# TensorE's waits ahead of small-tile products: on a semaphore instruction, or on the first product

**Trace summary.** How to read it: one execution, slowest core, us unless ns; L and a number is a source line. 1 busy time by engine, 2 the same in 40 slices (tenths; PEclk the granted TensorE clock), 3 DMA queues, 4 the chain that set the end, 5 groups by cost and what they waited for, 6 DMA issues and landing times.

```text
span 2586.3 us, 102174 instructions
## 1 busy us (share of the span) xinstructions
PE 2430.3 (94%) x44496; PEld 1880.6 (73%) x44496; DVE 1670.5 (65%) x2955; ACT 1493.0 (58%) x3237; POOL 1809.1 (70%) x1837
## 2 busy tenths in 40 slices
PE   4899999999999999999999999999999999999899
PEld 3677777777777777777777777777777777777544
DVE  6676666667766766667666666676667666765422
ACT  2765565665656656656556566665565666655211
POOL 2787777778877777788777777787777777877300
PEclk8899999999999999999999999999999999999999
DMA  3111111111111101111111101111111111111100
GB/s 112 42 29 35 38 33 25 26 42 29 37 35 37 38 17 34 33 42 29 35 38 34 26 25 42 30 37 35 38 38 20 31 33 42 29 36 27 37 27 17
DMA packets 71051, 89.94 MB, mean 35 GB/s; under 512 B 16720, under 2 KB 39376, under 8 KB 70480
## 3 DMA queue, kind: packets, MB, share of 16 engines
q1 hardware_dynamic: 70608, 83.40, 12.7%
HBM read 78.30 MB, written 5.08 MB: 32 GB/s over the span
## 4 chain that ended last, share of the span: by engine, by line
PE 62%; DVE 31%; issue 4%; ACT 1%; DMA 1%; DVEq 1%; POOL 0%; POOLq 0%; SPq 0%; ACTq 0%
PE ps_two L427 9%; DVE cacc L919 9%; PE ps_two L625 9%; DVE XW L1004 6%; PE ps_p L565 5%; DVE XW L1015 4%; PE ps_p L443 3%; PE ps_state L591 3%; PE ps_two L615 3%; PE ps_p L439 3%; PE ps_two L419 3%; DVE hT L1074 2%; PE ps_p L457 2%; DVE Vn L1034 2%; PE ps_p L573 2%
## 5 line engine op out<-in xcount | busy, mean ns | idle before, releaser
L1157 POOL TENSOR_TENSOR Sd<-St,el 128x512 f32<-128x512 f32 x192 | 201.3, 1048 | 508.7 <-ACT eg L731 410.5
L1195 POOL TENSOR_SCALAR hT<-idx_s,lutb 128x134 f32<-128x134 int32 x480 | 355.4, 743 | 27.1
L1034 DVE TENSOR_SCALAR Vn<-ps_p,bR 128x128 f32<-128x128 f32 x512 | 165.4, 349 | 265.8 <-PE ps_p L538 179.3
L807 ACT ACTIVATE Xs<-XW 64x512 f32<-64x512 f32 x320 | 201.1, 628 | 186.2 <-DVE XW L1015 177.6
L919 DVE SCALAR_TENSOR_TENSOR cacc<-ps_two,cw,cacc 128x1022 f32<-128x1022 f32 (+2 forms) x192 | 243.1, 1266 | 41.8 <-ACT cacc L705 31.4
L919 DVE SCALAR_TENSOR_TENSOR cacc<-ps_state,cw,cacc 128x1022 f32<-128x1022 f32 (+2 forms) x192 | 244.4, 1273 | 38.0 <-ACT cacc L705 24.1
L407 PE MATMUL ps_state<-xnT,w_qkv 128*128 128x256 f32 x1024 | 256.9, 394 | 5.9 <-DVEq L924 5.9
L407 PE MATMUL ps_two<-xnT,w_qkv 128*128 128x256 f32 x1024 | 255.0, 392 | 0.0
L439 PEld LDWEIGHTS ps_p<-XW,U 64*64 64x64 f32 x5120 | 170.1, 136 | 112.0 <-issue 111.7
L427 PE MATMUL ps_two<-xnT,w_z 128*128 128x512 f32 x512 | 244.9, 611 | 0.8
L439 PE MATMUL ps_p<-XW,U 64*64 64x64 f32 x5120 | 189.5, 222 | 52.4 <-DVE XW L1004 49.5
(11 more groups left out here) (165 smaller groups left out, 6248.4 us busy)
## 6 DMA issues: line engine op xcount, KB each, us to landing
qg<-g_scratch SPq DMA_DIRECT2D x64, 512.0 KB, 7.5
g_st<-g_scratch SPq DMA_DIRECT2D x64, 256.0 KB, 5.8
w_qkv<-in_wqkvz SPq DMA_DIRECT2D x16, 512.0 KB, 3.8
w_z<-in_wqkvz SPq DMA_DIRECT2D x16, 256.0 KB, 3.1
w_o<-in_wout SPq DMA_DIRECT2D x16, 256.0 KB, 2.7
idx_s<-in_idx SPq DMA_DIRECT2D x32, 67.0 KB, 1.8
fw_scratch<-looked_up SPq DMA_DIRECT2D x32, 67.0 KB, 1.7
Kg<-in_x SPq DMA_DIRECT2D x2, 1024.0 KB, 6.1
```

What stands on the lines that cost most here:

```text
L807: act.activation(Xs[(1 - a) * C:(2 - a) * C], X[a * C:(a + 1) * C, 1], ACT.Copy).then_inc(s["x_c"], 1)
L1034: dve.tensor_scalar(Vn[:, cur, b], bank[:, 0:P], bR[:, R.par, b, c:c + 1], None, ALU.mult).then_inc(done, 1)
L1157: pool.tensor_tensor(Sd[:, :, :, :], St[:, c % 2, :, :, :], el[:, R.par, :, :, c].unsqueeze(3).broadcast_to([P, BB, RATIO, P]), ALU.mult). ...
L1195: m = pool.tensor_scalar(slots[k], idx_s[:, :], float(k), lutb[:, k:k + 1], ALU.is_equal, ALU.mult)
```

**Timings so far.**

| | us |
|---|---|
| median of 3 runs | 2588.58 (2587.5 to 2590.91) |
| the profiled execution: its time, its span | 2588.13, 2586.3 |
| TensorE products busy | 2430.3 (94%) |
| TensorE weight loads busy | 1880.6 (73%) |
| VectorE busy | 1670.5 (65%) |
| ScalarE busy | 1493.0 (58%) |
| GpSimd busy | 1809.1 (70%) |
| TensorE's granted clock | 0.992 of full speed |

**Task.**

```python
T = solve_triangular(eye + M, eye, lower=True)          # 64x64 per chunk
v_c = einsum('bhnij,bhnjd->bhnid', T, v_beta)
k_cumdecay = einsum('bhnij,bhnjd->bhnid', T, k_beta * exp(g)[..., None])
def step(state, inp):
    q_i, k_i, v_i, g_i, dec_i, kcd_i = inp
    attn = einsum('bhcd,bhed->bhce', q_i, k_i) * dec_i
    v_new = v_i - einsum('bhcd,bhde->bhce', kcd_i, state)
    out_i = einsum('bhcd,bhde->bhce', q_i * exp(g_i)[..., None], state) + einsum('bhce,bhed->bhcd', attn, v_new)
    g_last = g_i[..., -1]
    state = state * exp(g_last)[..., None, None] + einsum('bhcd,bhce->bhde', k_i * exp(g_last[..., None] - g_i)[..., None], v_new)
    return state, out_i
```

**Patch.** The five places that increment `tiled` on TensorE lose that instruction, and the semaphore goes. The wait that each of them carried, the last one written ahead of the group, now sits on the group's first product. No product, order or other semaphore changes.

```diff
@@ -430,7 +430,6 @@
 
             def products(banks, first):
 
-                pe.sem_inc(s["tiled"], 1)
                 for c in range(NC):
                     for a in range(RATIO):
                         same, other = slice(a * C, (a + 1) * C), slice((1 - a) * C, (2 - a) * C)
```

More of the change, by code:

```diff
@@ L206, in build @@
                  "ba_act g_c g_dup g_tr g_sc g_out fw_c fw_st ld_fw ld_fd zeroed tap0 taps silu sq n2_c rinv_c inv_o turned scaled "
-                 "normed_o dec_pool dec_small ss_c dec_act qg_c sd_c kg_c a_c u_c xs eye_c st_c x_c o_sq ff_gu ff_gate ff_h ff_y ff_sy fin x_again stored tiled").split()
+                 "normed_o dec_pool dec_small ss_c dec_act qg_c sd_c kg_c a_c u_c xs eye_c st_c x_c o_sq ff_gu ff_gate ff_h ff_y ff_sy fin x_again stored").split()
         s = {n: sem(n) for n in names}
```

**Effect.** The kernel needs nearly the same time, 0.21% less.

| | before | after |
|---|---|---|
| median of 17 runs, us | 2589.59 (2585.7 to 2591.26) | 2584.22 (2580.11 to 2586.91) |
| ratio to before, 95% interval | | 0.9979 [0.9973, 0.9986] |
| the profiled execution's span, us | 2586.3 | 2582.9 |
| instructions in the profile | 102174 | 101565 |
| TensorE products busy, us | 2430.3 | 2431.1 |

The change is faster by 5.4 us, under a sixth of the 35 us that were forecast, and the interval lies clear of 1. In the new kernel the lines have moved up: L439 is now L438, L591 is L587, L543 is L541, L1004 is L999, L1053 is L1048.

What follows compares the result with a forecast made beforehand. Two loops were taken to alternate as the limit: the recurrence's TensorE-VectorE ring and, in the inversion's middle levels, VectorE's taps. Recurrence 1.0 us plus other groups made 1.1 us by 32 rounds, 35 us: 2553 us, between 2515 and 2597.

Steps and rivals of the forecast that it cites:

- four tiles at a time, at about 0.05 us a pass, need only 0.15 us: Recurrence, sixteen products of Kd with Vn: estimated own time between first and last start, against 0.40 us seen.
- The 0.2 us a step, and the 1.0 us a round made of it: Recurrence: second batch's group and St 0.2 us earlier; three steps a round in full, four about half, 1.0 us.
- That the semaphore instruction waits for earlier products to end: Recurrence: the second batch's group starts only when the first's products have fully ended, explaining the other 0.25 us.
- The other groups 0.1 to 0.2 us a round together: Groups outside those seven recurrence steps, mostly following full-array products: those on the path gain this much together.
- What a change of tiling costs: Other groups, mostly behind full-array products: the change of tiling leaves part of the gap; no separate size given.
- That shorter TensorE groups buy nothing in the middle levels: Middle levels of the inversion: VectorE's taps fill the time, so shorter TensorE groups gain nothing.
- The way to a slower kernel, that a wait on a small product holds things up longer than one at the sequencer,: Small-tile groups: held weight loads or tiles, 0.1 us in half of 928 groups, 46 us more, 2635 us; slower 0.24.

**Why the prediction was wrong.**

The measured outcome is 5.4 us less (2589.59 to 2584.22 us, ratio 0.9979 [0.9973, 0.9986]), where 35 us less was forecast. The main cause is the place of one wait. At the head of each inversion level TensorE waits for VectorE's transpose; that wait moved from a semaphore instruction onto the first small product, which then starts 0.05 instead of 0.14 us after the transpose. Leaving out the semaphore instructions in the inversion alone gave the whole gain (2583.73 us, ratio 0.9979); leaving out only the other nineteen a round made the kernel slower (2596.0 us, ratio 1.003). Putting the inversion's back, but ahead of the waits, kept the gain (2583.67 us).

- **The step that failed: "four tiles at a time, at about 0.05 us a pass, need only 0.15 us".** The forecast saw 0.40 us from the first to the last of sixteen small products, took 0.15 us for their own, and blamed 0.25 us on the semaphore instruction between the two batches. But a set of four passes at 128 columns takes 0.11 us, the first one 0.16 us, so the three steps from set to set fill 0.38 of the 0.40 us, and the last set's four starts the rest. Without the instruction the sixteen still take 0.67 us and St follows St at the same 2.35 us; with half the columns the 0.40 us fell to 0.24 us. The trace of before held the warning: products of the full array with 256 columns came every 0.22 us (L407, starts at 1060.59, 1060.81 and 1061.02 us). The 0.2 us a step, and the 1.0 us a round made of it, was nothing.
- **That the semaphore instruction waits for earlier products to end** was an inference from that sum, and falls with it. In the trace of before the second batch's semaphore instruction was over before the first batch's products ended, in all 224 steps, and the second batch's set came 0.11 us after the one before it, as without the instruction. Its cost has another form: it stands between the end of a late wait and the first product. A second one behind the same wait moved the start from 0.14 to 0.29 us, and the kernel to 2620.54 us.
- **"The other groups 0.1 to 0.2 us a round together"** came out near, at some 4.3 us over 31 rounds (0.14 us a round), but by luck, as a balance of other things than the forecast named: 2.8 us from level 2, 2.8 us from levels 3 to 5, mostly pauses that did not come back, and 1.2 us lost in the rest of the round. What a change of tiling costs, to which the forecast gave part of the gap, no run tried.
- **That shorter TensorE groups buy nothing in the middle levels** held. The groups of levels 3 to 5 also start 0.09 us earlier, and the projection behind them starts 1.27 to 1.36 us after the transpose as before, since its bank is not free sooner.
- **The way to a slower kernel, that a wait on a small product holds things up longer than one at the sequencer,** is the reverse of what the runs show: 0.05 against 0.14 us after the transpose. What did cost was an early wait on the product with the late one left on a semaphore instruction ahead of it: at the last recurrence step the products start 0.14 us after Vn instead of 0.10. With those two waits swapped they start 0.06 us after it.

The Trainium skill, "Advanced Engine Details and Errata", section "Sequencer Loop", describes the sequencer as pushing an engine's instructions into a queue, with their wait for semaphores as a later step, and as starting control instructions itself. The traces agree in direction, with 0.05 us where the late wait rides the product and 0.14 us where it sits ahead of it; how deep the queue was filled, no run here shows.

**What to carry to other kernels.**

Look in the built program at which of several waits the first instruction of a group carries, and see that it is the one that ends last; here the order of the wait lines decided it, and each such place was worth 0.05 to 0.09 us. One such place is left in both kernels: ahead of the projection of level 5 the wait for its bank, the late one, sits on a semaphore instruction and the product carries the early wait for its weights. It starts 0.20 us after VectorE frees the bank, where the projections of levels 3 and 4, which carry that wait themselves, start 0.11 us after; no run swapped them. Count such a gain only where the engine really waits and where the next consumer isn't held by something else: 128 of the first groups started earlier, and only level 2 passed all of it on. Before a gap is blamed on an instruction that the timeline doesn't show, look for it in the view of its own line, and take the length of a pass from a row of the same width and type, not from an estimate; a factor of two there made up the whole forecast.

**What the runs showed of the hardware that was not expected.**

- One more semaphore instruction behind a late wait cost 0.15 us at the start of the group (0.14 to 0.29 us), more than the first one's 0.09 us over a wait on the product.
- With the late wait on a semaphore instruction, groups of small products stop now and then in the middle, for up to 0.97 us between two starts, with no wait there: 11 such pauses of over 0.12 us before, 19 with the inversion's instructions kept and the others left out, 30 with them doubled, 1 to 3 with the wait on the product, in one trace of each kernel. Of the 60 in the first three, 57 come at the same row, the 193rd or 194th, of a block of 256 of TensorE's instruction rows, for each of which the trace has one packet of 16384 bytes on the queue marked "instruction". With the wait on the product the same places pass without a pause; why is open.
- Where the wait rides the product, the step from the first four passes of the group to the next is 0.09 us (median) and not 0.06 us, and the group is no longer for it: from its start to the projection behind it level 2 takes 1.09 us in both kernels.
